# Last stage of a transformer kernel: seven left taps in sixteen on GpSimd, three roundings in eight on VectorE

**Profile.** The page is one execution under the profiler, slowest core; times in us unless marked ns, Lnnn a source line. Parts: engine busy times, 40 slices in busy tenths (PEclk is TensorE's granted clock), DMA queues, the critical chain, the costliest instruction groups (busy, mean ns, idle before and its releaser), DMA issues.

```text
span 2118.1 us, 34656 instructions
## 1 busy us (share of the span) xinstructions
PE 1905.5 (90%) x13740; PEld 1102.2 (52%) x13740; DVE 1545.1 (73%) x2457; ACT 1095.7 (52%) x1516; POOL 557.9 (26%) x530
## 2 busy tenths in 40 slices
PE   6799999999996999999999579999994479988897
PEld 4566666666664444444444246666663134444443
DVE  6877877777677554444553469888986689999986
ACT  2654444344357433233443145556544498888884
POOL 1432222222120001110010112222221026666665
PEclk9899999999998999999999889999997699999998
DMA  5210000000131000000000120000001000000001
GB/s 202 81 41 1 1 1 1 1 1 2 44 120 48 3 0 0 0 0 0 0 0 1 35 107 2 1 1 2 2 1 40 0 1 0 21 21 21 27 34 40
DMA packets 22552, 47.99 MB, mean 23 GB/s; under 512 B 4353, under 2 KB 4481, under 8 KB 21377
## 3 DMA queue, kind: packets, MB, share of 16 engines
q1 hardware_dynamic: 22416, 46.10, 6.0%
HBM read 37.70 MB, written 8.39 MB: 22 GB/s over the span
## 4 chain that ended last, share of the span: by engine, by line
PE 70%; DVE 15%; ACT 8%; issue 4%; POOL 2%; DMA 1%; ACTq 0%; POOLq 0%; DVEq 0%; SPq 0%
PE psum L896 11%; PE psum L810 11%; PE psum L1581 10%; PE psum L1594 10%; PE psum L864 4%; PE psum L853 4%; PE psum L877 3%; PE psum L2026 2%; PE psum L833 2%; PE psum L2038 2%; PE psum L887 2%; PE psum L821 1%; DVE work_mem L2160 1%; DVE w_mem L2168 1%; PE psum L1564 1%
## 5 line engine op out<-in xcount | busy, mean ns | idle before, releaser
L1134 POOL TENSOR_TENSOR work_mem<-work_mem 128x616 f32<-128x616 f32 x128 | 155.6, 1216 | 575.2 <-DVE work_mem L1016 575.2
L2026 PE MATMUL psum<-w_mem 128*128 128x512 f16 x1024 | 245.5, 386 | 39.3 <-DVE work_mem L2160 37.7
L810 PE MATMUL psum<-work_mem,w_mem 128*128 128x512 f16 x1152 | 262.7, 381 | 3.7 <-DVE work_mem L1053 1.6
L896 PE MATMUL psum<-w_mem,work_mem 128*128 128x512 f16 x1152 | 262.0, 382 | 4.4 <-DVE work_mem L1071 4.4
L1581 PE MATMUL psum<-work_mem,w_mem 128*128 128x512 f16 x1024 | 240.7, 379 | 0.0
L1594 PE MATMUL psum<-w_mem,work_mem 128*128 128x512 f16 x1024 | 223.5, 379 | 0.0
L964 ACT ACTIVATE work_mem<-psum 77x1024 f16<-77x1024 f32 x128 | 130.2, 1017 | 127.2 <-PE psum L864 126.7
L2275 POOL TENSOR_TENSOR work_mem<-work_mem,ctxT 128x512 f32<-128x512 f32 x120 | 180.4, 1536 | 26.6 <-DVE ctxT L2201 15.0
L2026 PEld LDWEIGHTS psum<-w_mem 128*128 128x128 f16 x1024 | 98.6, 99 | 165.1 <-DVE work_mem L2160 50.0
L896 PEld LDWEIGHTS psum<-w_mem,work_mem 128*128 128x128 f16 x1152 | 112.1, 98 | 130.0 <-DVE work_mem L1071 4.8
L810 PEld LDWEIGHTS psum<-work_mem,w_mem 128*128 128x128 f16 x1152 | 110.7, 98 | 126.2 <-issue 4.3
(11 more groups left out here) (286 smaller groups left out, 3551.7 us busy)
## 6 DMA issues: line engine op xcount, KB each, us to landing
x_sb<-in_x SPq DMA_DIRECT2D x8, 1024.0 KB, 7.7
out_x<-x_sb SPq DMA_DIRECT2D x8, 1024.0 KB, 4.3
w_mem<-in_w_fc SPq DMA_DIRECT2D x2, 2048.0 KB, 11.4
work_mem<-in_w_proj SPq DMA_DIRECT2D x1, 4096.0 KB, 15.8
work_mem<-in_w2T SPq DMA_DIRECT2D x4, 1024.0 KB, 10.9
x_sb<-in_L_wkv SPq DMA_DIRECT2D x2, 1536.0 KB, 14.1
w_mem<-in_w1T SPq DMA_DIRECT2D x3, 1024.0 KB, 7.1
x_sb<-in_L_wq SPq DMA_DIRECT2D x1, 2048.0 KB, 7.6
```

Of the source, the lines that this page charges most:

```text
L810: last = pe.matmul(psum[:, bank(p), :], wq[:, wi, k, j * P:(j + 1) * P], xT[:, xi, k, :], start=(n == 0), stop=(n == 3 * KC - 1))
L896: last = pe.matmul(psum[:, bank(p), :], oT[:, t % 2, oi, c, :], wo[:, wi, c, :], start=(n == 0), stop=(n == 3 * OC - 1))
L1134: pool.tensor_tensor(e[:, g0 % 2], e[:, g0 % 2], mx[:, g0 % 2].unsqueeze(2).to_broadcast([P, 8, NKEY]), ALU.subtract).then_inc(less, 1)
L2026: last = pe.matmul(psum[:, g % FB, :], w["w1"][:, n % KC, m * P:(m + 1) * P], xT[:, b % 2, n // KC, n % KC, :], start=(n == 0), stop=(n == ...
```

**Old kernel.**

| what | us |
|---|---|
| median of 3 runs | 2117.73 (2117.56 to 2120.21) |
| the profiled execution, its own time | 2120.15 |
| span of that execution | 2118.1 |
| busy over the span: PE / DVE / ACT / POOL | 1905.5 / 1545.1 / 1095.7 / 557.9 |
| last stage, 1705 to 2118: PE / DVE / ACT / POOL | 359.2 / 375.2 / 332.9 / 239.6 |

**Computes.**

```python
def act_quant(x):
    scale = 127.0 / clip(max(abs(x), axis=-1), 1e-05)
    return clip(round(x * scale), -128, 127) / scale

def _L1_ffn_ref(x, w1, conv_w, conv_b, w2):      # D_MODEL 512, D_HIDDEN 2048
    h = bit_linear(x, w1)                        # act_quant(x) @ ternary(w1).T
    h = depthwise_conv1d(h, conv_w, conv_b)      # 3 taps along the 512 tokens
    h = silu(h)
    return bit_linear(h, w2)                     # act_quant(h) @ ternary(w2).T

x = x + _L1_ffn_ref(_layernorm(x), ...)
```

**Change tried.** The z ring grows from 10 to 12 rows and the y ring shrinks from 24 to 22. GpSimd adds the left tap in seven rows of sixteen instead of five, and VectorE rounds three pairs of eight instead of one. Some steps of the x tiles come earlier. Within a step, ScalarE takes the absolute value right after SiLU and stores the transposed x last; VectorE takes the hidden scale after the maxima and rounds after the left taps and the scalings; GpSimd's small normalisation steps come after its scalings.

```diff
-            ZR, YR, YC, FB, OB, MISC = 10, 24, 6, 3, 3, 7
+            ZR, YR, YC, FB, OB, MISC = 12, 22, 6, 3, 3, 7
...
-            by_pool = [1, 4, 5, 7, 11]
-            round_by_vector = [3]
+            by_pool = [1, 4, 5, 7, 9, 11, 15]
+            round_by_vector = [2, 5, 7]
             LEAD, X0 = 2, 7
-            STATS, RSTD, SCALE = 3, 5, 11
-            TILES, MAXES = [6, 7, 7, 9], [7, 8, 9, 10]
-            ROUNDS, DEQ = [12, 15], [15, 16]
-            TURNS = [MH + n - X0 for n in (8, 11, 12, 14)]
+            STATS, RSTD, SCALE = 3, 3, 11
+            TILES, MAXES = [6, 6, 7, 7], [7, 7, 8, 9]
+            ROUNDS, DEQ = [11, 14], [14, 15]
+            TURNS = [MH + n - X0 for n in (8, 11, 12, 13)]
@@ scalar, within a step
                     for b, p in rows(g, silu_at):
                         activate(b, p)
+                    for b, p in rows(g, silu_at):
+                        absolute(b, p)
                     for b, i in rows(g, g_at):
                         if i not in round_by_vector:
                             round_y(b, i)
-                    for seq, t in x_events(g, [n - 1 for n in TURNS]):
-                        store_x(seq, t)
-                    for b, p in rows(g, silu_at):
-                        absolute(b, p)
                     for seq, t in x_events(g, TILES):
                         normalise(act, seq, t)
                     for seq, i in x_events(g, ROUNDS):
                         round_up(seq, (2 * i, 2 * i + 1))
+                    for seq, t in x_events(g, [n - 1 for n in TURNS]):
+                        store_x(seq, t)
@@ vector, within a step
-                    for b, _ in rows(g, [HSCALE]):
-                        hidden_scale(b)
                     for b, _ in rows(g, [STORE]):
                         store_scales(b)
                     for b, p in rows(g, max_at):
                         maximum(b, p)
+                    for b, _ in rows(g, [HSCALE]):
+                        hidden_scale(b)
...
-                    for b, i in rows(g, g_at):
-                        if i in round_by_vector:
-                            round_y(b, i)
...
                     for b, r in rows(g, f_at):
                         if (b, r) in f_dve:
                             scale_y(b, r)
+                    for b, i in rows(g, g_at):
+                        if i in round_by_vector:
+                            round_y(b, i)
@@ gpsimd, within a step
-                    for seq, _ in x_events(g, [RSTD]):
-                        norm.rstds(pool, seq)
                     for b, r in rows(g, f_at):
                         if (b, r) in f_pool:
                             scale_y(b, r)
+                    for seq, _ in x_events(g, [RSTD]):
+                        norm.rstds(pool, seq)
```

**Outcome.** New time over old: 0.9959, so close to no change.

| kernel | median us | runs | range us | ratio to before | 95% interval |
|---|---|---|---|---|---|
| before | 2119.62 | 7 | 2117.22 to 2120.21 | | |
| changed | 2111.40 | 7 | 2105.77 to 2113.65 | 0.9959 | 0.9947 to 0.9972 |

The change makes the kernel 8.2 us faster, 0.4%. The profiled execution of the changed kernel took 2107.49 us (span 2105.7 us), near the short end of the seven. Its span is 12.4 us shorter than that of before, and not all of that is the change: the first product of the last stage starts at 1678.3 us instead of 1681.1. From there to the end it is 427.4 us instead of 437.0, which is 9.6 us.

The account below looks back on a forecast made before the run. The prediction took VectorE's stream, work plus idle time, to bound the last stage. About 6 us more work less 10.4 us of regained waits gave about -4.5 us, hence 2113 us, range 2101 to 2125.

Parts of the forecast that it names:

- VectorE gets about 6 us more work: Last stage, VectorE: 16 left taps leave, sixteen roundings come, net about 6 us more work on the bound engine.
- The two terms: VectorE's work: 16 left taps at 738 ns take off 11.8 us; sixteen roundings at 1,108 ns add 17.7 us.
- 10.4 us of waits are regained: VectorE's idle time: maxima's 8.2 us wait for ScalarE and hidden scale reduction's 2.2 us for TensorE both vanish.
- The way to the other side: Regained waits reappear at right taps or x tiles stored last; only added VectorE work counts: about 2125 us; slower 0.31.
- ScalarE's relief is off the path: ScalarE gives 16 roundings, takes 16 scaled copies: 7.5 us less, off the path, but its results come earlier.
- The larger ring is worth little: The larger z ring lets GpSimd run ahead and is worth little alone; no size given.
- nothing in the tail: Tail: GpSimd and VectorE split scalings as before, TensorE's matmuls end it, so no gain was counted.

**Why the prediction came out right, and which of its steps did not.**

The main cause first. The last stage follows VectorE's stream of work and waits, and the change takes waits out of it. In the profiled executions the stage is 9.6 us shorter: VectorE's idle time fell by 11.0 us, from 45.5 to 34.5, and its busy time rose by 1.4, from 391.5 to 392.9. In a steady sequence it is 1.55 us, from 51.23 to 49.68: 0.58 us of work and 0.97 us of waiting. That takes the new steps of the x tiles, the new orders within a step, and at least one of the two new counts; neither the steps and orders together nor the counts alone do it. Put back one at a time in the changed kernel (2111.4 us), the steps cost 23.4 us, the orders 10.7 us, and both counts together 6.3 us. In the kernel before, the steps and orders without the counts gave 2.7 us, and the two counts without the rest made it 17.8 us slower.

- **The time.** 2113 us was forecast as the likeliest, 4.5 us less than before; 2111.4 us was measured, 8.2 us less. The times are closer than the gains, because the kernel before had a median of 2117.7 us when the forecast was made and of 2119.6 beside the changed kernel. The bound was named rightly: VectorE.
- **The step "VectorE gets about 6 us more work".** The two terms were right: the left taps fell from 62.7 to 50.9 us and the roundings rose from 8.9 to 26.4 us. The sum was wrong: VectorE's busy time rose by 1.4 us over the whole stage. The reason is that the prediction priced only the instructions that the diff counts. The x tiles' dequantisations, one step earlier, fell from 1,098 to 730 ns each, 1.47 us per sequence, because the second pair no longer runs beside GpSimd's scalings. VectorE's work per steady sequence fell by 0.58 us.
- **The step "10.4 us of waits are regained".** The amount was right, 11.0 us over the stage, but by luck in part, as the places were right only in part. The maxima's waits fell from 8.2 to 2.7 us. The idle time before the hidden scale's reduction fell only from 2.2 to 1.6 us, as it now waits 1.1 us for ScalarE. The largest part came from the right taps, whose waits fell from 9.5 to 1.3 us; the prediction had feared that these would rise. With the orders within a step put back alone the kernel took 2122.1 us.
- **The steps of the x tiles were left out of the sum**, and this is the step that failed: put back alone, they cost the most. With GpSimd's rstd two steps later the kernel took 2124.2 us, since ScalarE's normalisation then waits 2.3 us for it with the next row's middle tap behind it. With the x tiles rounded and dequantised one step later it took 2120.7 us. Either one alone takes the whole gain back. In the second of these kernels a steady sequence at full TensorE clock took 50.46 us, 0.8 more than in the changed kernel, and the three in which the clock fell to 0.50 for 3 to 7 us took 51.32 to 52.51.
- **The way to the other side**, that the regained waits come back elsewhere and only the added work counts (2125 us), didn't come about. When the counts change without the steps and the orders, the kernel takes 2137.2 us, but the loss is waits and not work: VectorE is idle 4.94 us per sequence instead of 1.79 and busy 0.23 us more.
- **"ScalarE's relief is off the path" was wrong.** With the new schedule and both old counts, VectorE waits 2.9 us per sequence for ScalarE, and the kernel takes 2117.7 us. Either count helps, each in its own way. With five left taps on GpSimd and three roundings on VectorE it took 2111.1 us: the roundings relieve ScalarE and fill the waits, and VectorE is idle 0.58 us per sequence. With seven taps and one rounding it took 2106.9 us: the waits for ScalarE of 1.9 and 1.0 us stay, and VectorE's work falls from 47.47 to 45.78 us. Both together, the changed kernel, gain nothing over either.
- **"The larger ring is worth little" and "nothing in the tail"** were right as far as the runs go. With the old counts and the new schedule, the old rings gave 2116.7 us and the new ones 2117.7 us. With the new counts no run put the rings back alone. From the last hidden scale to the end of the span it was 34.1 us before and 33.6 after.

The Trainium skill says, in "Perfetto Trace Analysis", section "Identifying the Most-Contended Engine", to optimise the engine with the highest occupancy first. The trace agrees on which engine that is, and the runs add to it: from both old counts, giving two more roundings to that engine, then busy 47.47 of 50.85 us, gained 6.5 us.

What stays open: no run separates VectorE's later dequantisation from ScalarE's later rounding, which moved with it. How much of the loss is TensorE's lower clock is open for two kernels that had it in every steady sequence: the one with the counts alone and the one with the steps put back. Nor is it settled that one rounding is better than three, as the intervals of those runs overlap.

**What to carry to other kernels.**

When five engines go through numbered steps in lockstep, price the instructions that merely move as carefully as those that are added: a move of one or two steps of small work cost 9 to 13 us here, more than two added roundings per sequence on the bound engine did (4.5 us, within the noise). Read the bound engine's idle time separately from its busy time for one period. Work that lands in one of its waits is free (the rounding of 1.53 us in a gap of 1.90), and work taken off it may only lengthen a wait. Undo the parts of a joint change from the changed kernel, not only one by one from the old: here two parts that give +17.8 and -2.7 us alone give -8.2 together. And compare periods at the same granted clock: one and the same kernel had steady sequences of 50.46 and 52.51 us.

**What the runs showed of the hardware.**

The price of a VectorE instruction between SBUF buffers depends on what GpSimd does at that moment, by a factor of up to three. Two 128x512 f32 tensor-scalar operations took 0.87 us beside an idle GpSimd and 2.71 us beside a busy one, and a 128x1024 one took 0.68 to 1.78 us. It holds even for tiny ones: the 128x4 operation at L2187 took 0.17 to 0.81 us. Operations that read PSUM were steady: the taps took 734 to 743 ns on average in every kernel here, whatever GpSimd did.

TensorE's granted clock can fall after a wait, but not after each wait of the same length. After 3.5 to 3.8 us of waiting for VectorE it stayed at 1.00 (2.4 GHz) in three of four steady sequences of the kernel before, and in one of four with the x tiles rounded and dequantised a step later; with the counts alone it fell in all four. Where it fell it was 0.50 (1.2 GHz) for 3 to 7 us. Such a stretch made a sequence 0.8 us longer in the kernel before (52.03 against 51.2), 0.9 to 2.1 us with the later rounding and dequantisation, and 0.1 to 0.3 us in the changed kernel, where TensorE had waited 2 us before it.
